# Cross-attention with folded projections: values turned through five PSUM banks at once, and the keys' low halves made on GpSimd

## What was changed

- The turned values go to five banks, three `t_bank`s and both `o_bank`s, directly after the mix of the last tile. Only the fifth bank waits, for the residual sum that frees `o_bank[1]`. No values are turned between the scores of the next step any more.
- VectorE adds the residual before it evicts the first bank of values, and takes the last reciprocal before the other evictions; ahead of the first batch the three reciprocals and the exponentials of all three banks also come before most evictions.
- The low halves of the next batch's keys move from VectorE (three at the end of two of the steps) to GpSimd, one piece at the end of each of six steps. The last two are made in the steps half=4b+2, par=1 and half=4b+3, par=0. TensorE's wait for them, ahead of the step half=4b+3, par=1, now counts all six.
- ScalarE's high halves of these pieces are also spread, one a step.
- The last key chunk has 128 rows instead of 80; the added columns of the probabilities are zeroed once.

```diff
-            def vo_banks(b, banks, first=False):
+            def vo_banks(b, first=False):
...
-                elif banks[0] == 0:
+                else:
                     pe.wait_ge(pt_lo, NT * T * b)
-                for g in banks:
-                    if g >= NT:
-                        pe.wait_ge(vo_lo, NV * b + g - NT + 1)
+                for g in range(NV):
+                    if g == NT + 1 and not first:
+                        pe.wait_ge(y_added, T * b)
...
# TensorE, turn
                     if after_vo is not None:
-                        pe.wait_ge(vo_lo, after_vo + (4, 5, 3)[j])
+                        pe.wait_ge(vo_lo, after_vo + j + 1)
...
# TensorE, step
                     scores_bank(n + 1, 1 - par, 0, b)
-                    if after_vo is not None:
-                        vo_banks(b, range(NT, NV))
                     scores_bank(n + 1, 1 - par, 1, b)
...
# TensorE, batch
                 if not last:
-                    pe.wait_ge(a_lo, NA * (b + 2) - ND)
+                    pe.wait_ge(a_lo, NA * (b + 1) + ND)
                 step(4 * b + 3, 1, b + 1, with_scores=not last)
                 if not last:
-                    vo_banks(b + 1, range(NT))
+                    vo_banks(b + 1)
...
# ScalarE, batch
                     if not last:
                         a_piece_hi(b + 1, i, 0)
-                        a_piece_hi(b + 1, i, 1)
                     step(T * b + 2 * i + 2, 0)
                     if not last:
-                        a_piece_hi(b + 1, i, 2)
+                        a_piece_hi(b + 1, i, 1)
...
                 step(T * b + T - 3, 1)
+                a_piece_hi(b + 1, 0, 2)
                 step(T * b + T - 2, 0)
+                a_piece_hi(b + 1, 1, 2)
                 step(T * b + T - 1, 1)
...
# VectorE, batch
                 with dve.Fori(0, 2) as i:
                     step(4 * b + i, 1)
-                    step(4 * b + i + 1, 0, early=None if last else lambda: a_early(i), late=None if last else lambda: a_late(i))
+                    step(4 * b + i + 1, 0)
...
-                step(4 * b + 3, 1, mask_b=b + 1, early=lambda: vo_first_bank(b + 1))
-                residual(T * b + T - 1, 4 * b + 3, 1)
+                def residual_and_vo():
+                    residual(T * b + T - 1, 4 * b + 3, 1)
+                    vo_first_bank(b + 1)
+
+                step(4 * b + 3, 1, mask_b=b + 1, early=residual_and_vo)
+                vo_bank_lo(b + 1, 1)
+                vo_bank_lo(b + 1, 2)
                 statistics(T * b + T - 1, 1)
-                for g in range(1, NT):
-                    vo_bank_lo(b + 1, g)
...
# GpSimd
+            def a_piece_lo(b, c, s, done):
+                pool.wait_ge(a_hi, NA * b + done)
+                nc.gpsimd.tensor_tensor(a_piece(b, LO, c, s), a_raw_piece(b, c, s), a_piece(b, HI, c, s).bitcast(F32),
+                                        ALU.subtract).then_inc(a_lo, 1)
...
-            with pool.Fori(0, HALVES - 2) as half:
+            with pool.Fori(0, B - 1) as b:
+                with pool.Fori(0, 2) as i:
+                    step(4 * b + i, 1)
+                    a_piece_lo(b + 1, i, 0, 2 * i + 1)
+                    step(4 * b + i + 1, 0)
+                    a_piece_lo(b + 1, i, 1, 2 * i + 2)
+                step(4 * b + 2, 1)
+                a_piece_lo(b + 1, 0, 2, 5)
+                step(4 * b + 3, 0)
+                a_piece_lo(b + 1, 1, 2, 6)
+                step(4 * b + 3, 1)
+                step(4 * b + 4, 0)
+            with pool.Fori(HALVES - 4, HALVES - 2) as half:
                 step(half, 1)
                 step(half + 1, 0)
```

More of the change, by code:

```diff
@@ L44, in build @@
     NC = -(-HK // P)
-    CW = [min(P, HK - c * P) for c in range(NC)]
+    HKP = NC * P
     KB = B * LK
@@ L118, in build @@
         xt = [sb(f"xt{i}", [P, 2, ND, P], F32R) for i in range(2)]
-        probs = [sb(f"probs{i}", [P, HK], F32) for i in range(2)]
+        probs = [sb(f"probs{i}", [P, HKP], F32) for i in range(2)]
         xt_raw = [sb(f"xt_raw{i}", [P, ND, P], F32) for i in range(2)]
@@ L150, in build @@
         out_sent = [sem(f"out_sent{i}") for i in range(2)]
-        consts = sem("consts")
+        zeroed, consts = sem("zeroed"), sem("consts")
         ctx_hi, ctx_hi_dve, ctx_lo = sem("ctx_hi"), sem("ctx_hi_dve"), sem("ctx_lo")
@@ L158, in build @@
         w_made, w_stored = sem("w_made"), [sem(f"w_stored{e}") for e in range(2)]
-        a_hi, a_lo, a_lo_pool = sem("a_hi"), sem("a_lo"), sem("a_lo_pool")
+        a_hi, a_lo, a_lo_first = sem("a_hi"), sem("a_lo"), sem("a_lo_first")
         vo_made, vo_hi, vo_hi_dve, vo_lo = (sem(n) for n in ("vo_made", "vo_hi", "vo_hi_dve", "vo_lo"))
@@ L181, in build @@
         S_RING = [0, 1, 5]
+        vo_bank = [t_bank[0], t_bank[1], t_bank[2], o_bank[0], o_bank[1]]
         def a_rows_of(c, j, e):
@@ L212, in key_chunk @@
         def key_chunk(rows, c):
-            return rows[:, c * P:c * P + CW[c]]
+            return rows[:, c * P:(c + 1) * P]
         def a_slot(b, part):
@@ L372, in vo_banks @@
                             at = (c % 2) * D + dc * P
-                            last = nc.tensor.transpose(t_bank[g % NT][0:CW[c], at:at + P], key_chunk(vo_all[:, ND * b + dc, :], c), ident[:])
+                            last = nc.tensor.transpose(vo_bank[g][:, at:at + P], key_chunk(vo_all[:, ND * b + dc, :], c), ident[:])
                     last.then_inc(vo_made, 1)
@@ L380, in scores_bank @@
                     if s < 2:
-                        pe.wait_ge(a_lo, ND * (s + 1))
+                        pe.wait_ge(a_lo_first, ND * (s + 1))
                     else:
-                        pe.wait_ge(a_lo_pool, ND)
+                        pe.wait_ge(a_lo, ND)
                     w_stored_wait(NF - len(ring) + S_RING[s])
@@ L407, in turn @@
                         c = 4 * j + i
-                        last = nc.tensor.transpose(t_bank[j][0:CW[c], i * P:(i + 1) * P], key_chunk(probs[par], c), ident[:])
+                        last = nc.tensor.transpose(t_bank[j][:, i * P:(i + 1) * P], key_chunk(probs[par], c), ident[:])
                     last.then_inc(turned, 1)
@@ L416, in mix @@
                         pe.wait_ge(pt_hi if s == HI else pt_lo, NT * n + c // 4 + 1)
-                    last = nc.tensor.matmul(o_bank[par][:, 0:D], pt[par][0:CW[c], s, c, :], vo[0:CW[c], m, c, :],
+                    last = nc.tensor.matmul(o_bank[par][:, 0:D], pt[par][:, s, c, :], vo[:, m, c, :],
                                             start=(i == 0), stop=(i == len(work) - 1))
@@ L456, in _ @@
                 scores_bank(0, 0, s, 0, first=True)
-            vo_banks(0, range(NT), first=True)
+            vo_banks(0, first=True)
             for b in range(B):
@@ L517, in vo_bank_hi @@
                 act.wait_ge(vo_made, NV * b + g + 1)
-                nc.scalar.activation(vo[:, HI, 2 * g:2 * g + 2, :].rearrange("p c n -> p (c n)"), t_bank[g % NT][:],
+                nc.scalar.activation(vo[:, HI, 2 * g:2 * g + 2, :].rearrange("p c n -> p (c n)"), vo_bank[g][:],
                                      ACT.Copy).then_inc(vo_hi, 1)
@@ L621, in _ @@
             exp_bank(0, 0, 1)
-            vo_bank_hi(0, 1)
-            vo_bank_hi(0, 2)
             exp_bank(0, 0, 2)
-            vo_bank_hi(0, 3)
-            vo_bank_hi(0, 4)
+            for g in range(1, NV):
+                vo_bank_hi(0, g)
             with act.Fori(0, B - 1) as b:
@@ L633, in _ @@
         def _(dve):
+            nc.vector.memset(probs[0][:, HK:HKP], 0.0)
+            nc.vector.memset(probs[1][:, HK:HKP], 0.0).then_inc(zeroed, 1)
             def minus_hi(out_lo, value, hi):
@@ L690, in a_piece_lo @@
                 dve.wait_ge(a_hi, NA * b + done)
-                minus_hi(a_piece(b, LO, c, s), a_raw_piece(b, c, s), a_piece(b, HI, c, s)).then_inc(a_lo, 1)
+                minus_hi(a_piece(b, LO, c, s), a_raw_piece(b, c, s), a_piece(b, HI, c, s)).then_inc(a_lo_first, 1)
             def max_bank(n, par, s, b=None):
@@ L723, in statistics @@
             def statistics(n, par):
-                dve.wait_ge(consts, 5)
+                dve.wait_ge(zeroed, 1)
                 dve.wait_ge(bn_done, n + 1)
@@ L760, in vo_bank_lo @@
                 part = [vo[:, s, 2 * g:2 * g + 2, :].rearrange("p c n -> p (c n)") for s in (HI, LO)]
-                minus_hi(part[LO], t_bank[g % NT][:], part[HI]).then_inc(vo_lo, 1)
+                minus_hi(part[LO], vo_bank[g][:], part[HI]).then_inc(vo_lo, 1)
             def step(half, par, vo_b=None, with_next=True, with_x=True, mask_b=None, early=None, late=None):
@@ L796, in batch @@
             def batch(b, last):
[L797 to L802, removed]
                 step(4 * b, 0, vo_b=b)
@@ L849, in _ @@
             max_bank(0, 0, 2, b=0)
+            invert_bank(0, 0, 0)
             vo_first_bank(0)
-            invert_bank(0, 0, 0)
+            invert_bank(0, 0, 1)
+            invert_bank(0, 0, 2)
             vo_bank_lo(0, 1)
-            invert_bank(0, 0, 1)
```

(9 more changed lines are left out.)

## The program it belongs to

```python
# x: (4, 1024, 256), ctx: (4, 77, 256), 16 heads of 64, all float32
Qh = (Q @ W_Q).reshape(B, Lq, H, D_K).transpose(0, 2, 1, 3)
Kh = (K @ W_K).reshape(B, Lk, H, D_K).transpose(0, 2, 1, 3)      # K = V = ctx
Vh = (V @ W_V).reshape(B, Lk, H, D_V).transpose(0, 2, 1, 3)
scores = jnp.einsum('bhqd,bhkd->bhqk', Qh, Kh) / jnp.sqrt(jnp.float32(D_K))
mask = jnp.triu(jnp.full((Lq, Lk), NEG_INF, jnp.float32), k=1)
attn = jax.nn.softmax(scores + mask, axis=-1)
ctx = jnp.einsum('bhqk,bhkd->bhqd', attn, Vh).transpose(0, 2, 1, 3).reshape(B, Lq, H * D_V)
x = Q + ctx @ W_O
mu = jnp.mean(x, axis=-1, keepdims=True)
var = jnp.mean(jnp.square(x - mu), axis=-1, keepdims=True)
out = (x - mu) * jax.lax.rsqrt(var + LN_EPS) * ln_gamma + ln_beta
```

## The kernel as it stood

| | before |
|---|---|
| measured, median of 3 | 316.41 us |
| the profiled execution | 315.77 us |
| its span | 313.9 us |
| TensorE busy | 301.6 us (96%) |
| ScalarE busy | 247.6 us (79%) |
| VectorE busy | 226.4 us (72%) |
| GpSimd busy | 197.3 us (63%) |
| TensorE in the chain that ended last | 84% |
| mean granted TensorE clock | 0.996 of full |

### Its profile

One profiled execution on the slowest core, in us unless ns is written; L12 is line 12 of the kernel. 1 busy time (PEld: TensorE's weight loads), 2 busy tenths in 40 slices (PEclk: granted clock), 3 DMA queues, 4 the chain that ended last, 5 costly groups with the idle time before them and its releaser, 6 DMA issues.

```text
span 313.9 us, 8036 instructions
## 1 busy us (share of the span) xinstructions
PE 301.6 (96%) x2244; PEld 286.5 (91%) x2244; DVE 226.4 (72%) x561; ACT 247.6 (79%) x1228; POOL 197.3 (63%) x309
## 2 busy tenths in 40 slices
PE   7999979999999989999999899999999899999993
PEld 7999969999999989999999899999999799999993
DVE  3889886686866886696966866878768866666673
ACT  4999797879787887879787679889785877777780
POOL 1667243667777646767775676677675466777754
PEclk9999999999999999999999999999999999999998
DMA  7940001111121101111111101111111111111101
GB/s 211 345 155 3 3 1 33 53 50 51 33 54 48 46 23 52 50 50 50 50 50 50 52 17 52 49 34 50 50 50 52 50 49 43 48 47 34 33 33 36
DMA packets 18755, 17.61 MB, mean 56 GB/s; under 512 B 1840, under 2 KB 18736, under 8 KB 18736
## 3 DMA queue, kind: packets, MB, share of 16 engines
q1 hardware_dynamic: 18736, 17.36, 18.1%
HBM read 13.16 MB, written 4.19 MB: 55 GB/s over the span
## 4 chain that ended last, share of the span: by engine, by line
PE 84%; DVE 6%; ACT 5%; DMA 2%; issue 1%; POOL 0%; SPq 0%; POOLq 0%; DVEq 0%; ACTq 0%
PE o_bank L417 36%; PE s_bank L389 33%; PE t_bank L408 12%; DVE a_all L678 2%; DMA raw_k<-in_L_xattn_W_K_dram 2%; ACT probs L499 1%; DVE vo_room L635 1%; PE t_bank L373 1%; PE t_bank L326 1%; PE s_bank L326 1%; DVE vo_room L752 1%; ACT a_room L492 1%; ACT pair_room L549 1%; ACT pair_room L544 1%; DVE bn_raw L721 1%
## 5 line engine op out<-in xcount | busy, mean ns | idle before, releaser
L499 ACT ACTIVATE probs<-s_bank,neg_max 128x77 f32<-128x77 f32 x512 | 159.4, 375 | 48.4 <-DVE neg_max L702 48.4
L882 POOL TENSOR_TENSOR probs<-probs,inv_sum 128x462 f32<-128x462 f32 (+1 forms) x94 | 88.9, 955 | 81.8 <-DVE inv_sum L707 81.8
L499 ACT ACTIVATION_READ_ACCUMULATOR probs<-s_bank,neg_max 128x1 f32 x512 | 131.2, 257 | 0.0
L389 PE MATMUL s_bank<-a_room,xt 128*128 128x462 f32 (+1 forms) x576 | 122.6, 356 | 0.0
L417 PEld LDWEIGHTS o_bank<-vo_room,pt 128*128 128x128 f32 (+1 forms) x960 | 118.3, 188 | 1.5
L417 PE MATMUL o_bank<-vo_room,pt 128*128 128x256 f32 (+1 forms) x960 | 119.2, 281 | 0.0
L389 PEld LDWEIGHTS s_bank<-a_room,xt 128*128 128x128 f32 x576 | 95.2, 189 | 5.8 <-issue 0.2
L702 DVE TENSOR_REDUCE neg_max<-s_bank 128x6 f32<-128x462 f32 (+1 forms) x96 | 55.6, 579 | 17.2 <-PE s_bank L389 16.7
L635 DVE TENSOR_TENSOR pt<-t_bank,pt 128x512 fp32r<-128x512 f32 (+1 forms) x96 | 51.6, 592 | 0.3 <-ACT pt L507 0.3
L707 DVE RECIPROCAL inv_sum<-exp_sum 128x6 f32<-128x6 f32 (+1 forms) x96 | 17.5, 182 | 44.7 <-ACT probs L499 44.7
L507 ACT ACTIVATE pt<-t_bank 128x512 fp32r<-128x512 f32 (+1 forms) x96 | 44.1, 543 | 1.1 <-PE t_bank L408 1.1
(11 more groups left out here) (89 smaller groups left out, 240.2 us busy)
## 6 DMA issues: line engine op xcount, KB each, us to landing
xt_raw<-in_x_t_dram SPq DMA_DIRECT2D x32, 128.0 KB, 2.0
x_res<-in_x_dram SPq DMA_DIRECT2D x32, 128.0 KB, 2.0
out_dram<-o_tile SPq DMA_DIRECT2D x32, 128.0 KB, 1.7
raw_k<-in_L_xattn_W_K_dram SPq DMA_DIRECT2D x4, 256.0 KB, 4.6
raw_q<-in_W_Q_t_dram SPq DMA_DIRECT2D x4, 256.0 KB, 5.9
raw_v<-in_L_xattn_W_V_dram SPq DMA_DIRECT2D x4, 256.0 KB, 6.4
raw_o<-in_L_xattn_W_O_dram SPq DMA_DIRECT2D x4, 256.0 KB, 6.8
ctx_raw<-in_ctx_t_dram SPq DMA_DIRECT2D x1, 308.0 KB, 3.0
```

Source lines behind the costliest of these rows:

```text
L389: last = nc.tensor.matmul(s_bank[s][:, 0:hi - lo], xt[par][:, st, c, :], a_rows[:, bass.ds(a_slot(b, mv) * ND + c, 1), lo:hi].rearrange("p ...
L499: last = nc.scalar.activation(probs[par][:, h * LK:(h + 1) * LK], s_bank[s][:, (h - h0) * LK:(h - h0 + 1) * LK], ACT.Exp, bias=neg_max[:, ...
L882: nc.gpsimd.tensor_tensor(view, view, inv_sum[:, par, h0:h1].unsqueeze(2).to_broadcast([P, h1 - h0, LK]), ALU.mult).then_inc(scaled, 1)
```

## On the chip

The kernel now needs 1.3% more time.

The kernel after takes 320.3 us (median of four runs, 320.08 to 320.87) against 316.4 us. The ratio is 1.0127, 95% interval 1.011 to 1.0145. The forecast was 316.7 us, 315.0 to 318.6 us.

A forecast was written before the change was run, and what follows sets the result against it. TensorE was taken to set the pace: 4.1, 0.8 and 1.3 us won, together about 6.2, against 6.5 us of standing, about +0.3 on 316.4. It predicted 316.7 us, 8 times in 10 between 315.0 and 318.6 us.

The forecast's parts named there:

- TensorE sets the pace: In the tile loop, a plain step takes 8.04 us from one end of mix to the next, with no gap on TensorE.
- five banks remove the waits at a change of batch: At three changes of batch, TensorE's waits for evictions, 1.37 us each, should all go: 4.1 us won.
- the first mix starts 0.8 us earlier: Before the first batch, the mix that starts at 46.93 was estimated to start about 0.8 us earlier.
- six turnings get 0.21 us shorter: In steps where VectorE made low halves of keys, turning takes 1.09 instead of 1.30 us; six steps give 1.3 us.
- TensorE stands for the last piece of keys: At three changes of batch, TensorE waits about 2.2 us each for GpSimd's last piece of keys: 6.5 us lost.
- The step that failed: At three changes of batch, 6.5 us of standing was set against about 6.2 us won, about +0.3 us.
- The strongest way to the other side: GpSimd's piece runs in 0.95 us and stalls are partly caught up: near 315.0 us; faster by over 0.2%, chance 0.28.
- the last key chunk of 128 rows is free: The chunk of 128 rows should cost and save nothing.

## Review

### Why the prediction was wrong

The main cause of the measured 3.9 us: TensorE stood idle for 2.3 to 2.4 us at each of three changes of batch, 7.0 us in all, for a piece of keys that GpSimd made late, and behind two of the three stands it came back at half its clock. The stands and the slower matmuls behind them, another 3.9 us, outweighed the 6.4 us that the rest of the change won: +4.5 us by the traces, +3.9 by the times. With TensorE's wait for that piece moved down to the one score bank that reads it, and nothing else changed, the kernel took 309.17 instead of 320.3 us.

- **That TensorE sets the pace and that five banks remove the waits at a change of batch: right.** The forecast was 1.37 us each, 4.1 us in all, and the distance between two ends of mixes at a change of batch went from 11.66 to 10.20 us, 1.46 each and 4.4 in all. With the values turned through five banks, and the keys left as in the kernel before, the kernel took 311.34 us, 5.0 less than before.
- **That the first mix starts 0.8 us earlier: nearly right.** From the first score matmul to the end of the first mix it takes 15.56 instead of 16.29 us, 0.7 less.
- **That six turnings get 0.21 us shorter once VectorE no longer makes low halves: right.** All take 1.09 us. In the kernel before, two of the three pieces of such a step stood ahead of the last reciprocal on VectorE; with the keys alone back on VectorE the six turnings took 1.29 to 1.31 us again.
- **That TensorE stands for the last piece of keys: right in mechanism, a little too small.** The forecast was 2.2 us three times, and the longest stand was 2.41 us. I had read the end of the scaling, 1.06 us after its mix, from the first step after a change of batch. In a plain step of the kernel before, by GpSimd's timeline, it ends at 194.60 + 1.88 = 196.48, 1.25 us after the mix ended at 195.23. The piece of 1.11 us then gives 2.4 us. In all, 7.0 us against 6.5.

```profile
194.60 1.88 POOL L882 TENSOR_TENSOR probs<-probs,inv_sum 128x462 f32<-128x462 f32 x2
```

- **The step that failed: a stand was priced at its own length.** The forecast set 6.2 us won against 6.5 us of standing and had no term for what comes after a stand. The trace shows +3.9 us there: twelve score matmuls took 3.88 us for 2.12 behind the first stand, 3.30 and 2.39 us behind the others, and the turning after the second took 1.76 us for 1.09. The granted clock was 0.50 in the 2 us after the first stand (1.2 GHz), having been 1.00 (2.4 GHz) before. With the same stand filled by 21 idle turns of the identity, the clock stayed at 1.00, the twelve took 2.37 us and the kernel 317.69 us. So the clock costs 2.6 us by the times (320.3 - 317.69) and 3.1 us by the trace, and 0.25 us a time is TensorE beginning again. The kernel before gave no sign of it: at its change of batch at 175.5 us TensorE stood 1.1 us for an eviction, and the granted clock stayed at 1.00 in all windows around it. The window with most of that stand (start and end, length, the busy time of TensorE, its weight loads, VectorE, ScalarE and GpSimd, then the granted clock, 1.00, and two numbers on DMA):

```profile
177.50:179.20 1.70, 0.63 (x6) 0.39 (x4) 1.56 (x6) 0.93 (x2) 0.96 (x1) 1.00 0.39 100
```

- **The strongest way to the other side, faster by catching up and by a piece in 0.95 us: wrong.** The piece took 1.11 us with VectorE idle, and nothing was caught up: behind the stands the steps run without a gap on TensorE, at 10.20 and then 8.03 us, so it is TensorE itself that limits them.
- **That the last key chunk of 128 rows is free: right.** The mix takes 3.56 us before and after.

The Trainium skill, in "TensorE: Matmul & The Clock Gate", section "Part 1: The HAM clock gate", says that "the default state is throttled, and activity releases the throttle", with 1.2 and 2.4 GHz as its two levels. The traces agree: the granted clock was 0.50 behind two of the three stands, 1.00 again later in the same step, and 1.00 throughout once the stands were filled.

### What to carry to other kernels

Put a wait at the instruction that reads the data, not at the head of the group: here that alone was worth 11.1 us, since the matmuls ahead of it (two score banks and the turning, 3.2 us) cover the last 2.4 us of the producer. When work moves off a busy engine, ask when its result is ready, counted from the limiting engine's own time, and take that lateness from a plain step. Where TensorE is the limit and must stand, count more than the stand: in the kernel after, stands of 2.3 to 2.4 us brought between 0.27 and 1.85 us each on top of their length.

### What the runs showed of the hardware that was not expected

- Stands of 2.3 to 2.4 us brought TensorE back at half clock in four of six cases: in the kernel after at the first and second of three, in the kernel with only the keys' part of the change at the second and third. In the kernel before, the stand of 1.1 us at the change of batch at 175.5 us was followed by a clock of 1.00. Why one stand is followed by a fall and the next of about the same length is not, these runs don't show.
- After a stand the first twelve score matmuls take 2.38 and 2.39 us at full clock, 2.12 when they follow a mix directly. With TensorE kept busy by other work until the keys come it is much the same, 2.37 to 2.40 us.
- GpSimd subtracts a piece of 462 columns in 1.11 us, where it scales 462 columns in 0.94 us, both with VectorE nearly idle (one reciprocal of 0.19 us in the 3 us that hold the scaling and the piece).
